# Filter stages in plain float32, with each signal streamed twice, in place of bfloat16 parts

### What does this kernel compute?

```python
h = tokens * pos_embed                       # patch embedding with a class token: 64 images x 65 tokens x 128
X = layernorm(h)                             # then the filter stages:
x = jnp.einsum('btw,wvs->btvs', X, W_proj)   # 4 projections, T = 65
f = jnp.einsum('tw,wvs->tvs', pe, W_filt)    # 3 filters, a column of T taps per channel
x = jnp.concatenate([x, jnp.zeros_like(x)], axis=1)
f = jnp.concatenate([f, jnp.zeros_like(f)], axis=0)
n = x.shape[1]
Ff = jnp.fft.rfft(f, axis=0)
y = x[..., 0]
for i in range(STAGES):                      # 3 stages: causal convolution over the tokens, then a product
    Fy = jnp.fft.rfft(y, axis=1)
    y = jnp.fft.irfft(Fy * Ff[None, :, :, i], n=n, axis=1) * x[..., i + 1]
h = h + y[:, :T]
h = h + ffn(layernorm(h))                    # switch FFN: 16 experts, top 1, with capacity
```

### Which lines change?

The filter and the signal stay float32. A channel's product is one matmul of the 128x128 float32 matrix, and the 64 columns of the signal are streamed two times by a broadcast read: the first copy goes to columns 0:256 of a PSUM bank and the second to columns 256:512, which nothing reads. A group of 8 channels fills two banks in place of one, so PSUM holds four groups, and TensorE waits for the product of the group four before. The making of parts on ScalarE, VectorE and GpSimd is gone, for the filter and for the signal; the Toeplitz rows in DRAM and in SBUF are 4 bytes an element in place of 3 x 2. All eight zero blocks are set before the filter stages (one was set inside them), and the loop over the stages is written out. The diff, cut:

```diff
-PARTS = 4
+G4 = G8 // 2
+PAIRS = 4
...
-        f_rest = arena[0:TOK, a0:a0 + ST * HID]; a0 += ST * HID
-        f_parts = arena[0:TOK, a0:a0 + ST * 3 * HID // 2].bitcast(BF16).rearrange("p (n k c) -> p n k c", k=3, c=CQ)
-        a0 += ST * 3 * HID // 2
-        f_zero = arena[0:ST * 2 * NQ, a0:a0 + (TOK - 1) * 3 * CQ // 2].bitcast(BF16); a0 += (TOK - 1) * 3 * CQ // 2
+        f_rows = arena[0:TOK, a0:a0 + ST * HID]; a0 += ST * HID
+        f_zero = arena[0:ST * 2 * NQ, a0:a0 + (TOK - 1) * CQ]; a0 += (TOK - 1) * CQ
...
-        TW = 3 * P * CQ
-        toep = arena[:, 0:NQ * TW // 2].bitcast(BF16).rearrange("p (q n) -> p q n", q=NQ)
-
-        XO = NQ * TW // 2 - 2 * G8 * B
+        TW = P * CQ
+        toep = arena[:, 0:NQ * TW].rearrange("p (q n) -> p q n", q=NQ)
+
+        XO = 11264
+        assert NQ * TW <= XO
...
+        toep_rows = nc.dram_tensor("toeplitz_rows", [ST, 2, NQ, RHO, CQ], F32, kind="Internal").ap()
+
+
+        toep_copies = nc.dram_tensor("toeplitz_copies", [ST, 2, NQ, COPIES, RHO, CQ], F32, kind="Internal").ap()
...
+        def banks_of(n):
+
+            return ps[:, 2 * (n % PAIRS):2 * (n % PAIRS) + 2, :]
+
         def load_toeplitz(eng, i, pair, half):
 
             for w in range(TOK // COPIES):
                 s0 = half * TOK + w * COPIES
                 src = toep_copies[i, half, 2 * pair]
                 eng.dma_start(
-                    toep[s0:s0 + COPIES, 2 * pair:2 * pair + 2, half * TOK * 3 * CQ:(half + 1) * TOK * 3 * CQ],
-                    bass.AP(src.tensor, offset=src.offset + (TOK - 1 - w * COPIES) * 3 * CQ,
-                            ap=[[(RHO - 1) * 3 * CQ, COPIES], [COPIES * RHO * 3 * CQ, 2], [1, TOK * 3 * CQ]])
+                    toep[s0:s0 + COPIES, 2 * pair:2 * pair + 2, half * TOK * CQ:(half + 1) * TOK * CQ],
+                    bass.AP(src.tensor, offset=src.offset + (TOK - 1 - w * COPIES) * CQ,
+                            ap=[[(RHO - 1) * CQ, COPIES], [COPIES * RHO * CQ, 2], [1, TOK * CQ]])
...
-        def pool_parts_c(pool, n0, n1):
-            for n in range(n0, n1):
-                pool.wait_ge(part_b_ready, n + 1)
-                pool.tensor_tensor(parts[:, 2, n % PARTS], xs_m[:, n], parts[:, 1, n % PARTS], ALU.subtract).then_inc(part_c_ready, 1)
...
-            sp.wait_ge(toeplitz_blocks_zeroed, 2 * NQ - 1)
-            for pair, half in ((0, 0), (0, 1), (1, 0)):
-                load_toeplitz(sp, 0, pair, half)
-
-            sp.wait_ge(part_c_ready, 2)
-            load_toeplitz(sp, 0, 1, 1)
+            sp.wait_ge(toeplitz_blocks_zeroed, 2 * NQ)
+            for pair in range(2):
+                for half in range(2):
+                    load_toeplitz(sp, 0, pair, half)
...
-            pool_parts_c(pool, 0, 2)
-            pool.wait_ge(part_c_ready, 2)
-            zero_slot(NQ - 1, 0)
-            pool.wait_ge(toeplitz_blocks_zeroed, 2 * NQ)
-            pool_parts_c(pool, 2, ST * NS8)
...
-            act.activation(f_parts[:, :, 0], f_sums, ACT.Copy).then_inc(prepared_by_scalar, 1)
-            act.wait_ge(prepared_by_vector, V_FREST)
-            act.activation(f_parts[:, :, 1], f_rest_n, ACT.Copy).then_inc(prepared_by_scalar, 1)
+            act.activation(f_rows, ps[0:TOK, F_BANK, 0:ST * HID], ACT.Copy).then_inc(prepared_by_scalar, 1)
...
-            for st in range(ST):
-                for g in range(NS8 + 1):
-                    n = st * NS8 + g
-                    if g < NS8:
-                        if st:
-                            act.wait_ge(stage_output_ready, n - NS8 + 1)
-                        elif g == 0:
-                            act.wait_ge(class_token_gpsimd, 10)
-                        if n >= PARTS:
-                            act.wait_ge(convolved, n - PARTS + 1)
-                        act.activation(parts[:, 0, n % PARTS], xs_m[:, n], ACT.Copy).then_inc(part_a_ready, 1)
-                    if g:
-                        act.wait_ge(rest_ready, n)
-                        act.activation(parts[:, 1, (n - 1) % PARTS], xs_m[:, n - 1], ACT.Copy).then_inc(part_b_ready, 1)
...
-            dve.wait_ge(prepared_by_scalar, A_FA)
-            prep(dve.tensor_tensor(f_rest_n, f_sums, f_parts[:, :, 0], ALU.subtract))
-            dve.wait_ge(prepared_by_scalar, A_FB)
-            dve.wait_ge(prepared_by_vector, V_FREST)
-            prep(dve.tensor_tensor(f_parts[:, :, 2], f_rest_n, f_parts[:, :, 1], ALU.subtract))
...
-            def rest(n):
-
-                if n >= NS8:
-                    dve.wait_ge(stage_output_ready, n - NS8 + 1)
-                dve.wait_ge(part_a_ready, n + 1)
-                dve.tensor_tensor(xs_m[:, n], xs_m[:, n], parts[:, 0, n % PARTS], ALU.subtract).then_inc(rest_ready, 1)
-
             def multiply(n):
 
                 g = n % NS8
                 dve.wait_ge(convolved, n + 1)
                 if n < (ST - 1) * NS8:
                     m = n + NS8
-                    dve.tensor_tensor(xs_m[:, m], ps[:, g, :], xs_m[:, m], ALU.mult).then_inc(stage_output_ready, 1)
+                    to = xs_m[:, m].rearrange("p (k n) -> p k n", k=2)
+                    dve.tensor_tensor(to, banks_of(n)[:, :, 0:G4 * B], to, ALU.mult).then_inc(stage_output_ready, 1)
                     return
-                src = ps[:, g, :].rearrange("p (v j u) -> p v j u", v=G8, u=2)
                 for half in range(2):
                     for par in range(2):
-                        to = x3_q[par * TOK:(par + 1) * TOK, half * HV + g * G8:half * HV + (g + 1) * G8]
-                        ins = dve.tensor_tensor(to, src[half * HV:(half + 1) * HV, :, :, par], to, ALU.mult)
+                        src = banks_of(n)[half * HV:(half + 1) * HV, :, 0:G4 * B].rearrange("p k (v j u) -> p k v j u", v=G4, u=2)
+                        to = x3_q[par * TOK:(par + 1) * TOK, half * HV + g * G8:half * HV + (g + 1) * G8].rearrange(
+                            "p (k v) j -> p k v j", k=2)
+                        ins = dve.tensor_tensor(to, src[:, :, :, :, par], to, ALU.mult)
                 ins.then_inc(stage_output_ready, 1)
-
-            dve.wait_ge(projections_moved_by_vector, moved(NG, NB)[0])
-            dve.wait_ge(projections_moved_by_scalar, moved(NG, NB)[1])
-            for n in range(PARTS):
-                rest(n)
 
             for n in range(ST * NS8):
                 multiply(n)
-                if n + PARTS < ST * NS8:
-                    rest(n + PARTS)
...
-            toep_v = toep.rearrange("p q (t k c) -> p q t k c", k=3, c=CQ)
-            with pe.Fori(0, ST) as st:
+            toep_v = toep.rearrange("p q (t c) -> p q t c", c=CQ)
+            pe.wait_ge(toeplitz_blocks_zeroed, 2 * NQ)
+            for st in range(ST):
                 for g in range(NS8):
-                    q = g // 2
-                    if g == 4:
-                        pe.wait_ge(toeplitz_blocks_zeroed, 2 * NQ)
+                    n = st * NS8 + g
                     if g % 4 == 0:
                         pe.wait_ge(toeplitz_loaded[g // 4], st * T_LOADED + T_LOADED)
-
-                    pe.wait_ge(part_a_ready, st * NS8 + (g + 1))
+                    if n >= PAIRS:
+                        pe.wait_ge(stage_output_ready, n - PAIRS + 1)
                     b, v0 = g * G8 // VB, g * G8 % VB
-                    rows = select[:, v0:v0 + G8].unsqueeze(2).to_broadcast([P, G8, B])
-                    bank = ps[:, g, :].rearrange("p (c b) -> p c b", c=G8)
-                    pe.matmul(bank, carry[:, bass.ds(st, 1), b, :].rearrange("p o n -> p (o n)"), rows, start=True, stop=False,
-                              skip_group_check=True)
-                    for j, ready in enumerate((part_a_ready, part_b_ready, part_c_ready)):
-                        if j:
-                            pe.wait_ge(ready, st * NS8 + (g + 1))
-                        for c in range(G8):
-                            for k in range(3 - j):
-                                ins = pe.matmul(ps[:, g, c * B:(c + 1) * B], toep_v[:, q, :, k, (g % 2) * G8 + c],
-                                                parts[:, j, g % PARTS, c * B:(c + 1) * B], start=False,
-                                                stop=(c == G8 - 1 and j == 2), skip_group_check=True)
+                    for k in range(2):
+                        bank = banks_of(n)[:, k]
+                        rows = select[:, v0 + k * G4:v0 + (k + 1) * G4].unsqueeze(2).to_broadcast([P, G4, B])
+                        pe.matmul(bank[:, 0:G4 * B].rearrange("p (c b) -> p c b", c=G4), carry[:, st, b, :], rows,
+                                  start=True, stop=False, skip_group_check=True)
+                        both = bank.rearrange("p (d n) -> p d n", d=2)
+                        for c in range(G4):
+                            x_c = xs_m[:, n, (k * G4 + c) * B:(k * G4 + c + 1) * B].unsqueeze(1).to_broadcast([P, 2, B])
+                            ins = pe.matmul(both[:, :, c * B:(c + 1) * B], toep_v[:, g // 2, :, (g % 2) * G8 + k * G4 + c], x_c,
```

(68 more changed lines are left out.)

### Where does the old version spend its time?

How to read it: one execution, slowest core, us unless ns; L and a number is a source line. 1 busy time by engine, 2 the same in 40 slices (tenths; PEclk the granted TensorE clock), 3 DMA queues, 4 the chain that set the end, 5 groups by cost and what they waited for, 6 DMA issues and landing times. The chain is left out here.

```text
span 592.6 us, 7894 instructions
## 1 busy us (share of the span) xinstructions
PE 443.9 (75%) x2657; PEld 337.9 (57%) x2665; DVE 487.0 (82%) x698; ACT 378.5 (64%) x444; POOL 163.7 (28%) x197
## 2 busy tenths in 40 slices
PE   2467777778678777776765569999918879999994
PEld 2245455555455555554543359899916757666663
DVE  5479997999799979998877764346998998999996
ACT  2299979997899889994898873333114454334431
POOL 7000000000000000602133143333272466666665
PEclk9879998999799999998777869898966998999998
DMA  7969565546564656783000027878000000000001
GB/s 246 235 171 226 141 187 166 160 132 194 158 168 120 194 151 196 301 125 40 2 0 1 0 36 98 122 108 117 3 2 2 0 19 0 19 19 19 18 19 38
DMA packets 56571, 58.55 MB, mean 99 GB/s; under 512 B 6264, under 2 KB 53704, under 8 KB 56032
## 3 DMA queue, kind: packets, MB, share of 16 engines
q1 hardware_dynamic: 55600, 57.70, 41.0%
q10 hardware_dynamic: 944, 0.53, 0.3%
HBM read 55.79 MB, written 7.10 MB: 106 GB/s over the span
## 5 line engine op out<-in xcount | busy, mean ns | idle before, releaser
L1283 DVE TENSOR_TENSOR ring_lo<-arena,ring_hi 84x2048 fp32r<-84x2048 f32 x56 | 213.9, 3854 | 27.8 <-ACT ring_hi L1146 16.0
L1146 ACT ACTIVATE ring_hi<-arena 84x2048 fp32r<-84x2048 f32 x42 | 161.4, 3901 | 18.8 <-DMA arena<-in_x_dram 11.5
L1491 PE MATMUL ps<-ring_lo,w_hi 128*128 128x512 f32 x224 | 68.2, 427 | 53.1 <-DVE ring_lo L1283 53.0
L1485 PE MATMUL ps<-ring_hi,w_hi 128*128 128x512 f32 x224 | 91.1, 407 | 17.4 <-ACT ring_hi L1135 11.5
L1485 PE MATMUL ps<-ring_hi,w_lo 128*128 128x512 f32 x224 | 90.1, 402 | 0.0
L1491 PEld LDWEIGHTS ps<-ring_lo,w_hi 128*128 128x128 f32 x224 | 38.6, 192 | 82.4 <-DVE ring_lo L1283 77.1
L1584 PEld LDWEIGHTS ps<-arena 128*128 128x128 bf16 x1152 | 78.0, 173 | 2.4 <-issue 1.0
L1584 PE MATMUL ps<-arena 128*128 128x64 bf16 x1152 | 78.3, 231 | 0.0
L785 DVE COPY_PREDICATED arena<-arena,ps 128x512 f32<-128x512 int32 x99 | 72.1, 734 | 7.5 <-ACT arena L616 0.7
L1069 POOL MEMSET arena<- 64x1536 f32 x8 | 10.8, 1382 | 229.3 <-DVE ring_lo L1283 229.2
L951 PE MATMUL ps<-w_hi,ring_hi 128*128 128x512 f32 x132 | 59.6, 452 | 7.1 <-DVE arena L785 7.1
(11 more groups left out here) (177 smaller groups left out, 644.1 us busy)
## 6 DMA issues: line engine op xcount, KB each, us to landing
arena<-in_x_dram SPq DMA_DIRECT2D x192, 196.0 KB
arena<-toeplitz_copies SPq DMA_DIRECT2D x48, 192.0 KB, 7.3
toeplitz_copies<-toeplitz_rows SPq DMA_DIRECT2D x1, 4572.0 KB
out_dram<-h SPq DMA_DIRECT2D x14, 128.0 KB, 2.4
arena<-in_L_tok_W_dram SPq DMA_DIRECT2D x1, 1176.0 KB, 7.1
con<-in_constants_dram SPq DMA_DIRECT2D x1, 297.5 KB, 3.3
arena<-in_L_attn_W_proj_dram ACTq DMA_DIRECT2D x1, 256.0 KB, 6.8
arena<-in_L_attn_W_filt_dram ACTq DMA_DIRECT2D x1, 192.0 KB, 6.7
```

The lines of the kernel that those rows point to most:

```text
L1146: act.activation(hi_chunk[0:ROWS, r], x_chunk[0:ROWS, u, :, k * CK:(k + 1) * CK], ACT.Copy).then_inc(high_parts_ready, 1)
L1283: dve.tensor_tensor(lo_chunk[0:ROWS, r], x_chunk[0:ROWS, u, :, k * CK:(k + 1) * CK], hi_chunk[0:ROWS, r].bitcast(F32), ALU.subtract).then_ ...
L1485: ins = pe.matmul(ps[:, u, :], w[:, a:a + HID], ring_hi[:, r, j * GT:(j + 1) * GT], start=(k == 0 and j == 0 and w is w_hi), stop=False)
L1491: ins = pe.matmul(ps[:, u, :], w_hi[:, a:a + HID], ring_lo[:, r, j * GT:(j + 1) * GT], start=False, stop=(k == NCK - 1 and j == CK - 1))
```

### How long did it take before?

| | |
|---|---|
| time, median of 3 runs | 596.02 us (594.74 to 596.39) |
| profiled execution | 594.35 us, span 592.6 us |
| mean granted TensorE clock | 0.912 |
| busy share | TensorE 75%, VectorE 82%, ScalarE 64%, GpSimd 28% |
| filter stages | 347.5 to 434.0 us of the span |
| filter loads from `toeplitz_copies` | 48 of 192.0 KB, 7.3 us to landing (median) |

### Faster or slower?

Slower: a run takes 0.63% more time than it did.

| | before | after |
|---|---|---|
| time, median | 596.02 us (594.58 to 596.39) | 599.03 us (598.5 to 601.09) |
| profiled execution | 594.35 us, span 592.6 us | 601.09 us, span 599.3 us |
| mean granted TensorE clock | 0.912 | 0.917 |
| filter stages, first matmul to last product | 347.5 to 434.0 us | 348.2 to 440.2 us |

The ratio of after to before is 1.0063, with a 95% interval of 1.0039 to 1.0086: the change makes the kernel slower, by about 3 us. The profiled execution of after is the slowest of five, so the spans differ by more than the medians: 6.7 us, of which 5.6 lie in the filter stages (92.0 us in place of 86.4).

A forecast was written before the change was run, and what follows sets the result against it. TensorE was taken to bound the first two filter stages, VectorE the last. Savings of 17.7, 4.1 and 0.7 us made 22.5 us, plus about 0.5 us from preparation, giving 573 us, range 567 to 581 us.

The forecast's parts named there:

- The step that failed: Filter stages: each of a float32 matmul's two records estimated at 120 to 135 ns, 16 records 1.9 to 2.2 us.
- 2.3 us for a group: Filter stages: 16 records in 1.9 to 2.2 us plus 0.3 us for the carry, 18.4 us a stage.
- The strongest way to slower: Filter stages: unhidden strided float32 weights, 260 ns a record, 4.5 us a group, 620 us; slower overall had chance 0.04.
- 9.2 to 10 were forecast: Filter loads of a pair: two thirds of the bytes, an estimated 9.2 to 10 us in place of 13.8.
- about 1 us each: Stage boundaries: about 1 us of waiting remains at each, as filter loads come close to the groups hiding them.
- 38.3 were forecast: Stages 0 and 1: 2 x 18.4 + 1.5 = 38.3 us, 17.7 us less than before.
- 24 were forecast: Last stage: VectorE's 32 products at 0.75 us each, 24 us.
- 26.3 were forecast: Last stage: 2.3 us for its first group, then 24 us of products, 26.3 us in all.
- the 4.1 us forecast from VectorE in the last stage: Last stage, paced by VectorE's products: 26.3 us in place of 30.4, 4.1 us less.
- gain of 0.7 us at the first matmul: Start of the filter stages: first matmul no longer waits for ScalarE's conversion of 0.64 us, 0.7 us less.
- 0.5 us in the preparation: Filter preparation: shorter after the change, about 0.5 us less.

### Why was the prediction wrong?

**What decided.** The change is slower because a float32 weight load of 128 elements that lie 64 bytes apart takes 0.218 us at a granted clock of 1.00, and each float32 matmul needs two such loads: 192 matmuls left 384 records of loads, and as many of matmuls. With only the weights read from adjacent elements the same kernel took 572.79 us (one run) in place of 599.03, and a load with its matmul record took 0.111 us at the same clock. That kernel multiplied by other filter taps, and so did one with its weights 16 bytes apart, which took 605.93 us (one run) and 0.233 us a load: it is the step that counts and not the values. The strided pace gives 16 x 0.218 us for a group of eight channels and 2 x 0.11 us for its two small matmuls that add the class token's share, 3.7 us, where the 48 bfloat16 matmuls with theirs took 3.31 us; 24 groups are 9.4 us more. Outside that pace the stages held 7.0 us before (86.4 less 24 x 3.31: waits for a filter load and a conversion, the last products) and 3.2 us after (92.0 less 24 x 3.70), so 3.8 us came back, and the stages took 5.6 us longer in the profiled executions. That length repeats: with adjacent columns of signal in place of the repeated read the stages took 92.1 us. The medians of the whole kernel differ by 3.0 us only; where the other 2.6 us lie isn't shown, outside the stages single executions differ by as much.

**The step that failed: 120 to 135 ns a record.** The prediction forecast 573 us, in a range from 567 to 581 us. It took 120 to 135 ns for each of the two records of a float32 matmul, 2.3 us for a group, from six matmuls of the preparation, which show twelve records in about 1.6 us. Those read their weights from adjacent columns (`wf_two[:, k * P:(k + 1) * P]`), at the full clock, as the stretch around it in the kernel after shows:

```profile
19.28:20.60 1.32, 1.32 (x12) 1.32 (x12) 1.19 (x3) 0.09 (x1) 0.00 (x0) 1.00 0.99 219
```

Twelve loads in 1.32 us are 110 ns each, which is just what the filter matmul takes when its weights are adjacent, 111 ns. In the change the filter's weights are `toep_v[:, g // 2, :, i]`, one element in each 16, and the term was mis-sized by that: 0.218 us in place of 0.12 to 0.135. The access pattern stood in the diff; a row measured on another pattern was carried over to it.

The Trainium skill, SBUF — State Buffer, section "Door 1: The DMA port swizzle", has a note on lines of 16 bytes: "each access that crosses to a new line pays a penalty", with 4 float32 or 8 bfloat16 elements as the distance that comes free. By the first half of that rule the runs agree: 218 ns at 64 bytes and 233 ns at 16 bytes against 111 ns for adjacent ones. They don't agree that a step of 4 float32 elements comes free, since that is the 16-byte step; the same note asks for two accesses to a line, and by that the 16-byte step pays as it did. No run here shows that lines of 16 bytes are the reason.

**It was not the streamed columns.** 128 columns went by in 0.111 us a record with adjacent weights, so they fit into half of what the record took. Nor was it the repeated read: with 128 adjacent columns of signal in its place the kernel took 599.92 us.

**The strongest way to slower was the right mechanism, its size and chance wrong.** The prediction named strided weights that aren't hidden behind the stream, at 260 ns a record and 620 us, with a chance of 0.04 for all of slower. The measured record is 218 ns. The trace of the kernel before held a warning that wasn't read. Its chain of waits and the granted clock (third from the end of a line) in two stretches:

```profile
348.15 3.10 PE ps L1584 x48
...
354.98 3.09 PE ps L1584 x48
```

```profile
347.50:351.00 3.50, 3.45 (x48) 3.21 (x49) 2.85 (x4) 2.89 (x6) 2.04 (x2) 0.50 0.02 7
...
354.50:357.90 3.40, 3.40 (x54) 3.33 (x53) 1.40 (x2) 1.16 (x2) 2.35 (x3) 1.00 1.03 131
```

The 48 matmuls of a group took 3.10 us at 0.50 and 3.09 us at 1.00, so something other than TensorE's clock set their pace. With only its weights adjacent the kernel before showed what: 29 ns a matmul in place of 64 at 1.00, 53 ns in place of 65 at 0.50, and 584.64 us (one run) in place of 594.88.

**What held, and what came out by luck.** With the weights adjacent, that is with the failed step out of the way, the kernel took 572.79 us against the 573 forecast. The parts agree less well than the sum. A group took 2.0 us and not 2.3. A pair of filter loads took 10.0 us (issued from 356.21, landed by 366.26), where 9.2 to 10 were forecast, but TensorE stood 2.1 and 2.2 us at the two boundaries and not about 1 us each, because the shorter groups hid less of the load. After each of these waits the granted clock was at 0.50 again for some 3 us, which the prediction had at nothing:

```profile
366.40:370.00 3.60, 3.60 (x20) 3.48 (x20) 0.12 (x1) 0.00 (x0) 0.00 (x0) 0.57 1.07 128
```

The first three half groups after the first wait took 4.8 us (366.31 to 371.12), where three at 1.00 take 3.0. So the first two stages took 40.0 us where 38.3 were forecast. The last stage became VectorE's as forecast, 32 products in 22.2 us where 24 were forecast, and took 25.4 us where 26.3 were forecast. That the total meets the forecast so closely is the errors' cancelling.

In the change itself the 4.1 us forecast from VectorE in the last stage were worth nothing: TensorE's eight groups took 29.6 us there, and VectorE waited for each. Nor does the forecast gain of 0.7 us at the first matmul and 0.5 us in the preparation show: the first filter matmul began at 348.2 us, where it was 347.5 before. In the five variants of the kernel after, whose preparation is the same, it began between 345.8 and 347.2 us, so a term of that size can't be read from one trace.

**The second copy.** The prediction took it as free and asked no more of it. Here it makes no difference that is clear of noise: 1.0063 of the kernel before with it (interval 1.0039 to 1.0086), 1.0046 without (1.0031 to 1.0062). With it the stages run at a granted clock of 1.00 and without it at 0.50, but the strided load takes 0.218 us in the one case and 0.201 in the other. With adjacent weights it decides: 572.79 us with it, 596.73 us without, where the granted clock stays at 0.50 (1.2 GHz) through the stages.

### What carries over to other kernels?

Before the cost of a matmul is taken from another row, compare how both read their weights: the step between the elements of a load, not only type, shape and count. If small matmuls keep their pace while the granted clock doubles, look at the weight load's access pattern first, and run it once with adjacent elements, whatever values lie there, to see what the pattern costs. A gain on TensorE is then soon limited by the next thing in line, here the filter DMAs and VectorE's products, and here each wait of TensorE for the filter DMAs also brought the granted clock down behind it, so work that out before changing the layout.

### What did the runs show of the hardware?

- A float32 weight load of 128 elements, with its matmul record of 128 columns behind it, takes 111 ns adjacent, 218 ns at 64 bytes and 233 ns at 16 bytes apart, at a granted clock of 1.00. At 0.50 with 64 columns it takes 200 ns adjacent and 201 ns at 64 bytes apart. So for float32 the 64-byte step costs nothing at the low clock and takes the whole gain of the high one.
- bfloat16 loads feel it too: at 1.00, 64 ns at 96 bytes apart (48 matmuls in 3.09 us), 29 ns adjacent; at 0.50, 65 ns and 53 ns. A float32 matmul of two records is 222 ns of adjacent loads against 29 for one bfloat16 matmul, and the six bfloat16 products together (174 ns) are faster than the one in float32. The Trainium skill, TensorE: Matmul & The Clock Gate, section "Weight-path perf modes — Fast Weight Load (FWL) and DoubleRow", says that a fast load reads 32 bits at a time and is on for 128 weights unless they are float32. 53 ns against 200, both with adjacent weights and 64 columns at a clock of 0.50, agrees in its direction; that the fast load is the reason isn't shown.
- Float32 loads with 64 columns of signal behind each left the granted clock at 0.50 for 80 us with TensorE busy all the time, with strided as with adjacent weights; nine executions of the strided kernel have a mean clock over the whole kernel of 0.837 to 0.852. With 128 columns behind each it was 1.00 from 353.8 us to the end of the stages, and five executions have means of 0.913 to 0.929. What decides it stays open.
